# The first x chunk of a LoRA layer, fetched in two halves, with the next fetches behind a wait

### Which function is being tuned?

```python
def ref(x, ids, W, bias, A, B):              # x: (8, 512, 2048), W: (2048, 2048)
    result = einsum('bsd,od->bso', x, W) + bias
    h = einsum('bsd,brd->bsr', x, A[ids])    # rank 16, one adapter of 32 for each batch row
    result = result + einsum('bsr,bor->bso', h, B[ids])
    return x + result                        # all float32
```

### What was edited?

The x of chunk 0 is fetched by two transfers, of partitions 0 to 63 and 64 to 127, each with its own semaphore. SyncE asks for both, then for the remaining four tiles' weight of chunk 0 (w0b), then waits until the first half has landed, and only then asks for chunk 1 and the rest. VectorE waits for both halves before it reads x of chunk 0.

```diff
+        x0a_landed = sem("x0a_landed")
...
         @block.sync
         def _(sp):
-            sp.dma_start(x_raw[:, 0, :], x_t[0]).then_inc(x_landed[0], DMA)
+            sp.dma_start(x_raw[0:P // 2, 0, :], x_t[0, 0:P // 2]).then_inc(x0a_landed, DMA)
+            sp.dma_start(x_raw[P // 2:P, 0, :], x_t[0, P // 2:P]).then_inc(x_landed[0], DMA)
             sp.dma_start(w_raw[:, 0, W0B:EARLY_W], w_early[0, :, W0B:EARLY_W]).then_inc(w_landed[0], DMA)
+            sp.wait_ge(x0a_landed, DMA)
             for c in range(1, CHUNKS):
                 sp.dma_start(x_raw[:, c, :], x_t[c]).then_inc(x_landed[c], DMA)
...
+            dve.wait_ge(x0a_landed, DMA)
             dve.wait_ge(x_landed[0], DMA)
             nc.vector.tensor_copy(x_hi[:, 0, :], x_raw[:, 0, :]).then_inc(x0_hi, 1)
```

### What did one profiled run look like?

How to read it: one execution, slowest core, us unless ns; L and a number is a source line. 1 busy time by engine, 2 the same in 40 slices (tenths; PEclk the granted TensorE clock), 3 DMA queues, 4 the chain that set the end, 5 groups by cost and what they waited for, 6 DMA issues and landing times.

```text
span 213.1 us, 2506 instructions; the slowest of 8 cores (191.8 to 213.1 us)
## 1 busy us (share of the span) xinstructions
PE 208.6 (98%) x883; PEld 168.1 (79%) x883; DVE 88.1 (41%) x116; ACT 64.9 (30%) x88; POOL 13.5 (6%) x28
## 2 busy tenths in 40 slices
PE   7899999999999999999999999999999999999994
PEld 5688888688688778867888788888888888888884
DVE  0576876967966264415545005050140505010102
ACT  2466647768345164314011101111101111000000
POOL 1001400200000000000431001010010101010100
PEclk9988888888888888888888888888888899999999
DMA  5998999796062220230843703507010101000001
GB/s 134 266 310 282 324 310 339 188 298 243 0 197 97 88 78 35 98 98 5 285 156 122 224 2 83 168 21 216 9 49 3 49 0 49 0 21 33 31 18 49
DMA packets 9213, 26.52 MB, mean 124 GB/s; under 512 B 1280, under 2 KB 1680, under 8 KB 9072
## 3 DMA queue, kind: packets, MB, share of 16 engines
q1 hardware_dynamic: 7344, 20.91, 31.9%
q0 software_dynamic: 1424, 5.12, 6.8%
q10 hardware_dynamic: 432, 0.33, 0.5%
HBM read 22.16 MB, written 4.19 MB: 124 GB/s over the span
## 4 chain that ended last, share of the span: by engine, by line
PE 95%; DMA 2%; DVE 1%; ACT 0%; issue 0%; DVEq 0%; ACTq 0%
PE bank L385 91%; PE bank L395 2%; DMA w_raw<-w_early 2%; PE bank L400 1%; PE bank L500 1%; ACT w_hi L243 0%; DVE stage L284 0%; DVE stage L376 0%; DVE stage L372 0%; PE bank L453 0%; PE bank L454 0%; DVEq L375 0%; DVEq L374 0%; DVEq L370 0%; DVEq L369 0%
## 5 line engine op out<-in xcount | busy, mean ns | idle before, releaser
L385 PE MATMUL bank<-x_hi,w_hi 128*128 128x512 f32 x253 | 92.5, 425 | 0.7 <-ACT w_hi L243 0.7
L385 PE MATMUL bank<-x_hi,w_lo 128*128 128x512 f32 x253 | 91.7, 422 | 0.0
L385 PE MATMUL bank<-x_lo,w_hi 128*128 128x512 f32 x253 | 91.7, 422 | 0.0
L385 PEld LDWEIGHTS bank<-x_hi,w_hi 128*128 128x128 f32 x253 | 52.9, 211 | 14.3 <-issue 3.9
L385 PEld LDWEIGHTS bank<-x_hi,w_lo 128*128 128x128 f32 x253 | 53.3, 211 | 11.0
L385 PEld LDWEIGHTS bank<-x_lo,w_hi 128*128 128x128 f32 x253 | 53.3, 211 | 10.8
L259 ACT CAST w_hi<-w_raw 128x1024 fp32r<-128x1024 f32 (+1 forms) x33 | 33.1, 1002 | 85.7 <-PE bank L385 83.2
L284 DVE SCALAR_TENSOR_TENSOR stage<-bank,bias_sb,x_raw 128x512 f32<-128x512 f32 (+1 forms) x16 | 11.3, 731 | 83.5 <-PE bank L385 71.7
L329 DVE TENSOR_TENSOR w_lo<-w_raw,w_hi 128x1024 fp32r<-128x1024 f32 (+1 forms) x33 | 37.8, 1161 | 18.1 <-ACT w_hi L259 17.8
L233 POOL DMA_DIRECT2D out_t<-stage x15 | 8.1, 542 | 153.5 <-DVE stage L284 153.0
L268 ACT CAST x_parts<-stage 128x512 bf16<-128x512 f32 x16 | 9.8, 621 | 11.7 <-DVE stage L345 11.7
(11 more groups left out here) (52 smaller groups left out, 37.8 us busy)
## 6 DMA issues: line engine op xcount, KB each, us to landing
w_raw<-w_late SPq DMA_DIRECT2D x18, 512.0 KB, 4.7
w_raw<-w_early SPq DMA_DIRECT2D x15, 448.0 KB, 10.6
x_raw<-x_t SPq DMA_DIRECT2D x16, 256.0 KB, 10.9
out_t<-stage POOLq DMA_DIRECT2D x15, 256.0 KB, 2.9
w_raw<-w_early SPq DMA_DIRECT2D x1, 256.0 KB, 5.7
w_raw<-w_early ACTq DMA_DIRECT2D x1, 192.0 KB, 4.5
out_t<-stage SPq DMA_DIRECT2D x1, 128.0 KB, 1.7
out_t<-stage ACTq DMA_DIRECT2D x1, 128.0 KB, 1.7
```

Of the source, the lines that this page charges most:

```text
L385: return pe.matmul(banks[n % BANKS][:], ws[:, i % RING, col * P:(col + 1) * P], xs[:, c, :], start=start, stop=stop)
```

### How long did it take before?

| what | before |
|---|---|
| time, median of 3 runs | 215.53 us (215.32 to 215.58) |
| the profiled execution's own time | 214.65 us |
| its span (core 5, the slowest) | 213.1 us |
| spans of the cores | 212.6 to 213.1 us on cores 0 to 5; 191.8 and 192.4 us on cores 6 and 7 |
| mean granted TensorE clock | 0.858 to 0.860 on cores 0 to 5; 1.000 on cores 6 and 7 |
| TensorE busy | 208.6 us (98%) |
| VectorE, ScalarE busy | 88.1 us (41%), 64.9 us (30%) |
| HBM read, written | 22.16 MB, 4.19 MB |

### Faster or slower?

The edit cost 0.56% of the run time.

The changed kernel is slower: 216.8 us median of 6 runs against 215.4 us for the kernel before, ratio 1.0056 with a 95% interval of 1.0044 to 1.0067, which is about 1.2 us (0.0056 x 215.4). The forecast was 215.4 us, in a range of 214.6 to 216.3 us. The other five lie between 216.37 and 216.97 us.

What follows compares the result with a forecast made beforehand. TensorE was taken to bound the kernel, busy 208.6 of 213.1 us. Start -0.3 us and gap at chunk 1 +0.2 us summed to about -0.1 us, 215.4 us, range 214.6 to 216.3 us.

Steps and rivals of the forecast that it cites:

- TensorE bounds the kernel: Whole kernel: TensorE busy 208.6 of 213.1 us, so only its first real matmul's start and a gap soon after count.
- The first weight of chunk 0: Start of chunk 0: w0a expected 0.2 to 0.5 us earlier, as chunk 1 stays out of the way; start -0.3 us.
- the sum: Start and chunk 1: start -0.3 us plus gap at chunk 1 +0.2 us, about -0.1 us, giving 215.4 us.
- At most 0.73 us: TensorE's start: its idle time after the constant matmuls, which end at 5.55 us, taken as the most to gain.
- The weight of chunk 1 would land at 9.3 to 10.5 us: Before chunk 1: at 9.3 us the start's gain stays, at 9.9 us a gap mostly takes it; gap +0.2 us.
- The queues would run dry: Transfers between chunks 0 and 1: queues empty for perhaps half a microsecond, then chunk 1 competes with less.
- The 705 KB: Queues at the start: bytes moved by 5.25 us, read as what the queues had left of their own for chunk 0.
- The slower side: Chunk 1: weight lands at 10.8 us, rounded by 11.75 us, first matmul from 11.22 to about 12.0 us; slower, chance 0.27.

### Why was the prediction wrong?

The forecast was 215.4 us, 0.1 us faster than before; measured were 216.8 us, 0.56% slower. The main cause is that x of chunk 0 comes as two transfers of 64 partitions. With the same wait and the halves taken as columns of all 128 partitions the kernel is 0.20% slower than before, with the halves by partitions 0.56%; with the halves by partitions and no wait it is still 0.51% slower. So the shape of the halves makes about two thirds of the loss; the rest is left when they are columns, with or without the wait (0.20 and 0.18%), and no run divides it further. With the wait the intervals of the two shapes lie apart (1.0044 to 1.0067 against 1.0006 to 1.0033); without it they overlap (1.0008 to 1.0094 against 1.0006 to 1.0030), and there it is the traces that tell them apart: x is rounded at 6.52 us against 4.96 us.

The loss shows in two places. VectorE can round x only at 5.94 us as a mean over the cores, where it was 4.79 us, and TensorE starts at 6.63 instead of 6.07 us. The weight of chunk 1 is rounded at 11.15 instead of 9.69 us. The first matmul of chunk 1 moves from 11.11 to 12.29 us, and these 1.18 us are about the size of the loss of 1.2 us. On the slowest core, and on six others, it is the weight of chunk 1 that ends the last wait; the late start is hidden in front of that gap.

- **TensorE bounds the kernel, and only its start and a gap soon after can matter.** Right. The stretch from the first matmul of chunk 1 to the end is 201.9 us before and 202.1 us after on the slowest cores, at nearly the same granted clock (0.858 and 0.859).
- **The first weight of chunk 0 (its first three tiles) would land 0.2 to 0.5 us earlier, since chunk 1 stays out of its way, and TensorE would start 0.3 us earlier.** This step failed, in its reason and in its end. The weight was rounded at 4.03 instead of 4.96 us, but the wait had no part in that: with x whole and the wait alone it was rounded at 5.01 us, and with the halves alone at 3.95 us. That its landing was forecast the right way was luck. And the start did not follow, because it needs x as well. Of x the prediction took only the bytes, which do not change; measured, x is ready 1.15 us later, and the start moved by +0.56 us where -0.3 us stood in the sum.
- **At most 0.73 us were to gain at the start.** That is the idle time of one core, the slowest, on which this weight ended the wait. On four of the eight cores of the kernel before, x and this weight were both rounded by 4.5 us, and the first matmul followed the constant matmuls without an idle time, so an earlier landing could bring nothing. As a mean over the cores 0.27 us were to gain, less than the 0.3 us of the sum.
- **The weight of chunk 1 would land at 9.3 to 10.5 us and the gap cost 0.2 us.** That a gap could open here was right, the size was not. The weight was rounded at 9.87 to 11.93 us, and seven of eight cores had a gap, of 0.18 to 1.31 us, 0.61 us as a mean over all (0.07 us before). The reason was only half right: the later request alone does not do it. With x whole and the wait alone the weight was rounded at 9.84 us, 0.15 us later than before, and at 8.52 to 8.72 us on the four cores where the request went out as early as in the changed kernel. With the halves by partitions alone it was 10.02 us, and only the two together made 11.15 us.
- **The queues would run dry for half a microsecond.** The 705 KB that the prediction set against this are no cushion: they had moved by 5.25 us in the kernel before, and x and weight of chunk 0 are 721 KB in all. On the slowest core no bytes moved from 5.9 to 7.1 us, 1.2 us; on the others the rate fell below 140 GB/s for 0.45 to 1.35 us. In front of that stands a slump from 3.5 to 4.7 us that the sum did not have.
- **The slower side, a weight landing at 10.8 us and 216.3 us,** was near the measured mean (rounded at 11.15 us, 216.8 us), but it left the start where it was and had only the wait as its reason.
- **The wait as such.** In the changed kernel it is nearly even: without it x is cast 0.58 us later still and the gap goes; the time stays within the noise of the same value (1.0051 against 1.0056). With halves by columns no cost of it shows (1.0018 without, 1.0020 with, the first measured at full clock). With x whole it may cost something: the ratio is 1.0026, with an interval of 0.9983 to 1.0069.

The Trainium skill says of this very choice, in "DMA: Bandwidth & Descriptors", section "Rules for kernel authors", of two transfers to disjoint halves of the partitions: "Don't bother — they serialize", and to use one transfer of 128 partitions. The trace agrees that the second half comes well behind the first (the wait for the first half ends at 4.36 us, x is cast at 5.94 us, means). It shows more than a serial order: with two halves by columns and the same wait, that wait ends at 4.24 us and x is cast at 4.80 us, only 0.56 us behind.

What stays open is the mechanism inside the queue. That the shape counts is shown (columns against partitions, with and without the wait), and that the mere time of the request does not (the whole x asked for at 1.57 us was cast at 4.88 us, and the kernel took 1.0010 of the time before). Why the slump in the transfer rate begins as soon as about the first half of x and the first weight have moved, and why it fell ahead of x on four of eight cores when the bias (8 KB) was fetched in front, no run here separates; the longer request (0.57 against 0.39 us for SyncE) is a hint, not a cause that was shown.

### What carries over to other kernels?

When the first operands are fetched, keep each in one transfer over all 128 partitions, and ask for the one that the first instruction needs before anything small: here a split by partitions cost 1.06 to 1.15 us in its landing, and 8 KB in front 0.4 to 0.5 us as a mean, most of it on half the cores. A split by columns brought nothing either (0.18 and 0.20% slower). Before crediting an earlier landing, list every operand that the first matmul waits for, on every core, and see which landed last and whether it bound the start at all. A wait that keeps later transfers out of the way should be priced with the time in which the queues then stand empty, 1.2 us on the slowest core here, against the slack of the first thing that it holds back, 0.46 us here; and a run with the wait alone shows whether those transfers were in the way at all (here, with x whole, they were not: the first weight was rounded at 5.01 us against 4.96 us before).

### What did the hardware show unexpectedly?

- Nearly every traced start has a slump, mostly of 0.5 to 1.5 us and up to 2.1 us, in which a core moves 0 to 140 GB/s between rates of 300 to 400 GB/s. With the halves by partitions it begins at 3.35 to 3.95 us on all 32 traced cores (four kernels), when 315 to 420 KB have moved since 2 us; with x whole or in columns mostly at 4.1 to 5.9 us, and with the bias in front, on four cores, at 3.2 to 3.35 us. What stands in the queue then is late. In the kernel before that is the rest of chunk 0's weight, which has slack.
- A request for 64 partitions held SyncE for 0.56 to 0.58 us, one for 128 partitions with the same bytes for 0.38 to 0.42 us. The request for the rest of chunk 0's weight, unchanged, took 0.56 to 0.58 us behind the halves by partitions and 0.42 us in the kernel before.
- Asking for chunk 1 1.7 us later, at 6.05 instead of 4.36 us, moved the rounding of its weight by only 0.09 us, and that of its x came 0.78 us earlier.
